# Cross-attention and expert kernel: the loops of five engines take four contexts per trip in place of two

## What was changed

Each loop's body holds four contexts, and its counter steps by four. TensorE and ScalarE still loop over contexts 2 to 13, in three trips. VectorE, GpSimd and SyncE loop over 2 to 9 in two trips, and contexts 10 and 11 are written out with those after them. The two counted semaphore chains (`ch`) get their bases to match. The work of a context, its order and its waits are the same.

```diff
@@ iterate (TensorE with last = 14, SyncE with last = 12)
-            with eng.Fori(2, last - 1, 2) as i:
-                body(i, 0, STEADY[0])
-                body(i + 1, 1, STEADY[1])
+            last = 2 + (last - 2) // 4 * 4
+            with eng.Fori(2, last - 3, 4) as i:
+                for k in range(4):
+                    body(i + k, k % 2, STEADY[k % 2])
             for b in range(last, B):
                 body(b, b % 2, flags(b))
@@ GpSimd
-            with pool.Fori(2, B - 5, 2) as i:
+            with pool.Fori(2, B - 9, 4) as i:
                 ch.base, ch.n = PER2 // 2 * i - PER2 + n0, 0
-                body(i, 0, STEADY[0])
-                assert ch.n == PER + SPLIT_STEPS
-                body(i + 1, 1, STEADY[1])
-                assert ch.n == PER2
-            ch.base, ch.n = 0, n0 + (B - 6) // 2 * PER2
-            for b in range(B - 4, B):
+                for k in range(4):
+                    body(i + k, k % 2, STEADY[k % 2])
+                assert ch.n == 2 * PER2
+            ch.base, ch.n = 0, n0 + (B - 8) // 2 * PER2
+            for b in range(B - 6, B):
                 body(b, b % 2, flags(b))
@@ ScalarE
-            with act.Fori(2, B - 3, 2) as i:
-                body(i, 0, STEADY[0])
-                body(i + 1, 1, STEADY[1])
+            with act.Fori(2, B - 5, 4) as i:
+                for k in range(4):
+                    body(i + k, k % 2, STEADY[k % 2])
@@ VectorE
-            with dve.Fori(2, B - 5, 2) as i:
+            with dve.Fori(2, B - 9, 4) as i:
                 ch.base, ch.n = PER * i - 2 * PER + n0, 0
-                body(i, 0, STEADY[0])
-                ...
-                body(i + 1, 1, STEADY[1])
-                ...
-            ch.base, ch.n = 0, n0 + (B - 6) * PER
-            for b in range(B - 4, B):
+                for k in range(4):
+                    body(i + k, k % 2, STEADY[k % 2])
+                ...
+            ch.base, ch.n = 0, n0 + (B - 8) * PER
+            for b in range(B - 6, B):
                 body(b, b % 2, flags(b))
```

More of the change, by code:

```diff
@@ L1241, in _ @@
             n0, PER = ch.n, 1
-            with dve.Fori(2, B - 5, 2) as i:
+            with dve.Fori(2, B - 9, 4) as i:
                 ch.base, ch.n = PER * i - 2 * PER + n0, 0
-                body(i, 0, STEADY[0])
-                assert ch.n == PER
-                body(i + 1, 1, STEADY[1])
-                assert ch.n == 2 * PER
-            ch.base, ch.n = 0, n0 + (B - 6) * PER
-            for b in range(B - 4, B):
+                for k in range(4):
+                    body(i + k, k % 2, STEADY[k % 2])
+                assert ch.n == 4 * PER
+            ch.base, ch.n = 0, n0 + (B - 8) * PER
+            for b in range(B - 6, B):
                 body(b, b % 2, flags(b))
```

## The computation

```python
xn = _ln(x, ln1_s, ln1_b);  cn = _ln(context, lnc_s, lnc_b)
q = xn @ Wq;  k, v = jnp.split(cn @ Wkv, 2, axis=-1)        # then split into 16 heads
k = concatenate((null_k, k));  v = concatenate((null_v, v))
attn = softmax(einsum('bhid,bhjd->bhij', q * scale, k))
out = _ln(einsum('bhij,bhjd->bhid', attn, v) @ Wo, lno_s, lno_b)
x = x + tanh(g_xattn) * out
expert_id = argmax(_layernorm(x) @ wr + br)
x = x + tanh(g_ffn) * (gelu(_layernorm(x) @ w1[e] + b1[e]) @ w2[e] + b2[e])   # e = expert_id
```

## Where the time went without the edit

| | |
|---|---|
| time, median of 3 runs | 675.62 us (674.7 to 676.4) |
| the profiled execution: its own time | 677.5 us |
| the profiled execution: its span | 675.4 us |
| TensorE busy (matmul) | 638.6 us, 95% |
| VectorE busy | 540.6 us, 80% |
| ScalarE busy | 443.8 us, 66% |
| GpSimd busy | 420.4 us, 62% |
| TensorE on the chain that ended last | 61% of the span |
| instructions in the profile | 14117 |

### Its profile

One profiled execution on the slowest core, in us unless ns is written; L12 is line 12 of the kernel. 1 busy time (PEld: TensorE's weight loads), 2 busy tenths in 40 slices (PEclk: granted clock), 3 DMA queues, 4 the chain that ended last, 5 costly groups with the idle time before them and its releaser, 6 DMA issues.

```text
span 675.4 us, 14117 instructions
## 1 busy us (share of the span) xinstructions
PE 638.6 (95%) x4614; PEld 372.7 (55%) x4614; DVE 540.6 (80%) x958; ACT 443.8 (66%) x537; POOL 420.4 (62%) x492
## 2 busy tenths in 40 slices
PE   3788999999999999999999999999999998999995
PEld 2635555556554565556545655565556454554795
DVE  5875979797889889897989797979797878765355
ACT  2405686867577767767777677676867576577644
POOL 7478635888547764686368636864659695617303
PEclk9758999999999999999999999999999999999998
DMA  9336125252618171917182614651271512004112
GB/s 246 54 100 55 39 40 62 73 91 35 86 30 137 27 93 27 134 33 93 27 112 55 83 37 82 86 54 54 60 95 40 126 27 47 28 2 99 30 50 52
DMA packets 82440, 45.62 MB, mean 68 GB/s; under 512 B 65394, under 2 KB 75698, under 8 KB 82410
## 3 DMA queue, kind: packets, MB, share of 16 engines
q1 hardware_dynamic: 81400, 44.32, 38.3%
q0 software_dynamic: 448, 0.80, 0.4%
q10 hardware_dynamic: 562, 0.10, 0.1%
HBM read 29.19 MB, written 2.52 MB: 47 GB/s over the span
## 4 chain that ended last, share of the span: by engine, by line
PE 61%; POOL 14%; DVE 7%; DMA 7%; issue 6%; ACT 2%; SPq 2%; POOLq 1%; DVEq 0%; ACTq 0%
PE S L1413 22%; PE A L1433 21%; PE X L1472 9%; DVE PP L1092 2%; DMA S<-Af 2%; POOL z_lo L536 2%; DMA zTh<-z_hi 2%; POOL An L540 2%; PE A L1357 1%; POOL zf L521 1%; POOL zf L516 1%; DMA raw<-ctx_dram 1%; DMA Rb<-r_scratch 1%; POOL z_hi L530 1%; DVE mx L1158 1%
## 5 line engine op out<-in xcount | busy, mean ns | idle before, releaser
L811 ACT ACTIVATE S<-S,mb 125x896 f32<-125x896 f32 x192 | 187.7, 977 | 158.7 <-PE S L1413 156.5
L1092 DVE TENSOR_TENSOR PP<-S,PP 125x896 f16<-125x896 f32 x192 | 208.1, 1084 | 56.3 <-ACT PP L816 56.1
L1158 DVE TENSOR_REDUCE mx<-X 128x1 f32<-128x500 f32 x336 | 215.3, 670 | 25.4 <-PE X L1472 19.2
L1433 PE MATMUL A<-PP,z_hi 125*128 125x448 f16 x768 | 207.8, 352 | 0.1
L816 ACT ACTIVATE PP<-S 125x896 f16<-125x896 f32 x192 | 175.7, 915 | 5.6
L1472 PE MATMUL X<-zTh,qh 128*128 128x500 f16 x336 | 130.7, 394 | 10.3 <-DVE mx L1158 6.6
L1433 PE MATMUL A<-PP,z_lo 125*128 125x448 f16 x384 | 123.6, 352 | 0.0
L1433 PEld LDWEIGHTS A<-PP,z_hi 125*128 125x128 f16 x768 | 75.0, 98 | 70.1 <-DVE PP L1092 0.6
L1413 PE MATMUL S<-qh,zTh 128*128 128x448 f16 x384 | 104.1, 352 | 2.5 <-DVE PP L1092 2.5
L1413 PE MATMUL S<-qh,zTl 128*128 128x448 f16 x384 | 104.0, 352 | 0.0
L1413 PE MATMUL S<-ql,zTh 128*128 128x448 f16 x384 | 103.9, 352 | 0.0
(11 more groups left out here) (246 smaller groups left out, 917.1 us busy)
## 6 DMA issues: line engine op xcount, KB each, us to landing
raw<-ctx_dram SPq DMA_DIRECT2D x14, 750.0 KB
Rb<-r_scratch SPq DMA_DIRECT2D x16, 448.0 KB, 3.6
wst<-in_w_dram SPq DMA_DIRECT2D x16, 256.0 KB
w<-in_w_dram SPq DMA_DIRECT2D x8, 256.0 KB
raw<-ctx_dram SPq DMA_DIRECT2D x2, 672.0 KB
early<-in_Wkv_dram SPq DMA_DIRECT2D x2, 512.0 KB, 9.3
xs_scratch<-Wo_s SPq DMA_DIRECT2D x1, 784.0 KB, 5.9
ys_scratch<-raw SPq DMA_DIRECT2D x3, 224.0 KB, 2.5
```

The source lines that it names most:

```text
L811: act.activation(s, s, ACT.Exp, bias=mb[:, p, c:c + 1]).then_inc(e_done, 1)
L1092: dve.tensor_tensor(Pl[:, k, :].rearrange("p (a r) -> p a r", a=2), S[0:CK, 2 * (c % 2):2 * (c % 2) + 2, 0:HR], Ph[:, k, :].rearrange("p ( ...
L1158: dve.reduce_max(mx4[:, np_].rearrange("q k t -> q (k t)")[:, j:j + 1], X[:, j % 2, 0:KB], AX).then_inc(mx_red, 1)
L1433: ins = mm(A[:, a, 0:HR], z[:, p, c, :], q[:, k, a * HR:(a + 1) * HR], start=(c == 0 and n < 2), stop=(c == NC - 1 and n >= 4))
```

## Forecast, written ahead of the run

TensorE was taken to bound the loop; -1.35 us for jumps saved plus 1.1 to 2.2 us for new code gave -0.2 to +0.9 us, so 675.9 us, range 673.2 to 679.5 us.

## On the chip

Change in run time: +1.6%.

| | before | after |
|---|---|---|
| time, median of 6 runs each, side by side | 676.01 us (674.38 to 677.87) | 687.84 us (683.93 to 689.74) |
| ratio, after to before | | 1.0158, 95% interval 1.0132 to 1.0184 |
| span of the profiled execution | 675.4 us | 686.5 us |
| TensorE busy | 638.6 us | 640.6 us |
| instruction transfers, queue q8 / q14 | 18 / 12 | 44 / 30 |

What follows compares the result with a forecast made beforehand.

Steps and rivals of the forecast that it cites:

- TensorE bounds the loop, and only what delays it counts: Loop, two steady stretches: TensorE busy 34.70 of 34.90 us and all of 35.50 us; other engines have 4 us or more spare.
- Three jumps fewer are worth at most 1.35 us: TensorE's jumps back, five to two: idle time ahead of the first maximum's weight load, 0.45 us each, would be saved.
- New code costs 1.1 to 2.2 us: TensorE's contexts 4 and 5, run for the first time: one or two more stalls like the 1.12 us at context 3.
- The other engines' longer loops lie in their slack: VectorE, GpSimd, SyncE and ScalarE: their removed jumps, and new code at contexts 10 and 11, were expected to cost nothing.
- The rival: four contexts of TensorE's instructions do not stay close: About ten loop contexts each pay for new code: 5 to 9 us more, 681 us at low end; slower had chance 0.25.

## Looking back

### Why the prediction was wrong

I forecast 675.9 us, no difference that counts, with 679.5 us as the upper end. The kernel takes 687.84 us against 676.01 us, a ratio of 1.0158.

**The main cause** is that TensorE's loop of four contexts is loaded again in every trip, and its matmuls stand still for some 3 us at each jump back. In the changed kernel they stood still for 3.12 and 2.65 us at the two jumps, 5.8 of some 11 us lost, where the kernel before has no such wait. With TensorE's loop alone made longer the kernel was 1.04% slower (7.0 us), with its weight loads idle for 3.71 and 3.84 us at the two jumps. With the same contexts written out and no jump it was not slower (ratio 0.9981, 0.9957 to 1.0006), though it loads new instructions all the way. That it takes a jump and a reload together is shown by these comparisons; the instruction packets themselves mostly come just before the waits and not in them.

The Trainium skill, in "Runtime: NRT & Kernel Launch", section "Instruction fetch mechanics", gives TensorE room for 2048 instructions, refilled in blocks of 256, and says that a taken branch to a block that is not there forces a load first. The sizes here agree: a loop of 1053 instructions (counted in the program) was kept, with one packet of TensorE's instruction queue (q8) between 200 and 480 us, and one of 2103 was not, with 21 packets there. No size between was run, so the limit itself was not measured. The same section of the Trainium skill speaks of a window of two blocks for a jump; the loop of 1053 instructions is about four blocks long and jumped back with 0.34 us of idle time, so for TensorE the measurement shows more than that.

**The second cause** is one I had not thought of. SyncE issues four loads of an expert's weights and then a copy of 3.5 KB, S<-Af, that a sum on GpSimd waits for; what stands behind that sum in GpSimd's order is late with it, and so are the transposes that TensorE needs. Written without a jump between two contexts, SyncE issues this copy 0.26 us after the last load of weights in place of 0.75 to 0.83 us, and in most such places the sum starts some 10 us after the copy's issue. SyncE's loop alone made longer cost 0.74% (5.0 us). The loops of the four engines other than TensorE together cost 1.11%, as much as TensorE's alone, and nothing (0.9983, 0.9960 to 1.0006) once the weights were loaded behind that copy, an order that also cured one late copy of the kernel before. **The third** is VectorE's stall behind its own jump: the loops of VectorE, ScalarE and GpSimd made longer cost 0.32% (2.2 us).

The parts do not add up: 1.04% and 1.11% make 2.15%, and the whole change costs 1.58%. That the lateness of the others is partly hidden where TensorE stands still at a jump is an argument, and no run shows it by itself. What the trace shows is that in the changed kernel the copy was in time at contexts 4 and 8 with the same gap of 0.26 us (the sum 4.65 and 4.41 us after the issue), and late only at 10 and 12. So the short gap makes the lateness possible, not certain. The traces show what goes with it: how long before the copy SyncE began to issue the third load, the last of 256 KB.

```profile
208.21 1.37 SPq L396 DMA_DIRECT2D w<-in_w_dram  x1
...
210.27 0.48 SPq L417 DMA_DIRECT2D S<-Af  x1
...
428.86 0.46 SPq L396 DMA_DIRECT2D w<-in_w_dram  x1
...
430.02 0.48 SPq L417 DMA_DIRECT2D S<-Af  x1
```
At context 4 that issue took 1.37 us and at context 8 1.55 us, so the copy followed 2.06 and 2.24 us after its start and was in time; at context 10 it took 0.46 us, the copy followed after 1.16 us, and the sum started 9.93 us after the copy's issue. Over the even contexts 4 to 12 of the seven kernels with this order of loads, the sum started 9.4 to 12.5 us after the copy's issue in 12 of the 13 places where the copy followed within 1.2 us. In the 22 places where it followed after 1.6 us or more, the sum started within 5.1 us in 20, and in the other two it waited for ScalarE. No run sets this distance by itself, so it is not shown as the cause.

Step by step:
- *TensorE bounds the loop, and only what delays it counts.* Right: its busy time per pair of contexts stayed within 0.5 us.
- *Three jumps fewer are worth at most 1.35 us.* The term was read wrongly. It rested on idle time of TensorE's weight load that carries no releaser, 1.05 of its 1.8 us in one place. The matmul that follows that weight load, in the trace of before, names one, and so does the one at context 3:

```profile
170.81 0.40 PE L1472 MATMUL X<-zTh,qh 128*128 128x500 f16 x1 [0.71 <-DMA zTh<-z_hi]
...
416.81 0.39 PE L1472 MATMUL X<-zTh,qh 128*128 128x500 f16 x1 [0.64 <-DMA zTh<-z_hi]
```
  The 1.12 and 1.05 us of the weight loads stood ahead of matmuls that waited 0.71 and 0.64 us for a transpose. With all of TensorE's jumps gone, the kernel gained 0.2% with an interval that holds zero.
- *New code costs 1.1 to 2.2 us.* Wrong by the same reading: the wait taken as the price of new code was for the transpose. With TensorE's contexts written out in full, new code cost nothing (ratio 0.9981).
- *The other engines' longer loops lie in their slack.* This failed. The slack is real as an average, but the maxima of VectorE and the transposes stand on TensorE's path at the tops of contexts. These four loops alone cost 1.1%.
- *The rival: four contexts of TensorE's instructions do not stay close.* This is what happened, and the prediction named it; but I priced it per context of new code, at 5 to 9 us net, where it is a price per jump: in the changed kernel 3.12 and 2.65 us of idle matmuls, with the clock at 1.00 behind both, and with TensorE's loop alone longer 3.28 and 3.41 us, with some 1.5 us more behind each where the clock fell. The forecast of 675.9 us rested on this loop staying close to the engine, and that step failed. The count was at hand, but not its limit: the loop of before ran through with one packet of instructions in 280 us, so it was kept, and the new one is twice as long.

A part of the loss is TensorE's clock. In the changed kernel it was granted 0.52 of full speed from 173 to 176 us, about 1 us after the weight load's wait of 2.34 us at context 3; with TensorE's loop alone made longer it was 0.50 for some 3 us behind both jumps. That is about 1.5 us each time, since the work of those 3 us takes half as long at full speed. The kernel before kept 1.00 behind its wait of 1.12 us.

What stays open: why the wait for the transpose at context 3 grew, from 1.12 to 2.34 us of the weight load (0.71 to 1.93 us of the matmul). It may have little to do with the change: the weight load's wait there was 0.87 to 2.43 us in the traces of the other kernels, and 2.00 us in the one with TensorE's contexts written out, which was no slower. Open, too, is why the clock fell after some stalls and not after others (it was 1.00 behind that of 3.55 us at 279.6 us). No run isolated either.

### What to carry to other kernels

Before lengthening a loop, count the instructions of its body per engine, and compare the bytes of instruction transfers in the steady part: a loop that is kept shows next to none. A longer body can save little here, as taking away all of TensorE's jumps gained at most 0.4%, and one that is loaded again pays some 3 us of TensorE at every jump, which code without a loop does not. Jumps and register work on the engine that issues transfers also space those transfers out; put a small copy that others wait for ahead of large loads, and do not leave its place to that spacing. And read the idle time of a weight load together with that of its matmul: the releaser may stand on the second only.

### What the runs showed of the hardware

- A jump back of TensorE into a body of 1053 instructions left its weight load 0.34 us of idle time; one into 2103 instructions left 3.1 to 3.8 us. After weight-load waits of 2.34, 2.43, 2.53, 3.71 and 3.84 us the granted clock was 0.50 to 0.60 for some 3 to 4 us, and after those of 2.63, 3.08 and 3.55 us it was 1.00. In straight code, from 200 to 480 us, TensorE ran at full speed while 15 packets of 16 KB were loaded.
- q8 carried only TensorE's instructions (44 packets with its loop of four, whatever the others did; 18 with its loop of two; 37 written out), in 16 KB each. q14 carried those of other engines, in 8 KB each: 28 to 30 with VectorE, ScalarE and GpSimd over four contexts, 12 or 13 without.
- A copy of 3.5 KB issued 0.26 us behind about 770 KB of weight loads (0.10 to 0.27 us in all) let GpSimd's sum start 9.4 to 12.5 us after its issue in ten of twelve places, at contexts 4, 8, 10 and 12 of three kernels; behind a gap of 0.75 to 0.83 us, at contexts 4, 6, 8 and 10 of the kernel before, the sum started within 5.1 us each time.
